# Equal edges merged across eight columns for the end of the edge list, in a graph and expert kernel

### Which function is being tuned?

```python
x = x + _L0_gnn_ref(_layernorm(x), basis, w_comp, bias, src, dst, edge_type_8)  # segment_sum(t[etype, src], dst)
x = x + _L0_ffn_ref(_layernorm(x)[None], router_w, w1, w2, w3)[0]               # top 2 of 8 experts
x = x + _L1_gnn_ref(_layernorm(x), edge_index, W_root, W_neigh, b)
x = x + _L1_ffn_ref(_layernorm(x)[None], router_w, w1, b1, w2, b2)[0]

def _L1_gnn_ref(X, edge_index, W_root, W_neigh, b):
    row, col = edge_index[0], edge_index[1]
    deg = segment_sum(ones, row, n)
    denom = maximum(deg, 1.0)[:, None]
    neigh_mean = segment_sum(X[col], row, n) / denom
    H = relu(X @ W_root + neigh_mean @ W_neigh + b)
    diffs = abs(H[row] - H[col]) ** 2.0
    return tanh(segment_sum(diffs, row, n) / denom)
```

### Which lines change?

For the columns 268 to 387, the batches are eight columns wide. A column is then compared with both halves of its batch: as before with its own four columns, and by one more matmul, `same_others`, with the other four. Matches in the half before it get a bias of ONE more, so that they drop the edge; ScalarE writes these counts to `other_same`, and VectorE adds them to the first ones. The 120 extra matmuls and activations are spread over the columns from 100 on, two for every five. The part of the list that is placed first ends at column 268 instead of 320. The dump area for dropped edges is eight columns wide.

```diff
+WIDE = (268, 388)
+OTHERS = WIDE[1] - WIDE[0]
+U8 = 2 * U
-LINK_PARTS = (0, 320, C)
+LINK_PARTS = (0, WIDE[0], C)
...
+        def others_by(k):
+            return min(max(-(-2 * (k - CG) // 5), 0), OTHERS)
+
+        def batches():
+            narrow = [(c, c + U) for c in range(0, C, U) if not WIDE[0] <= c < WIDE[1]]
+            return sorted(narrow + [(c, c + U8) for c in range(*WIDE, U8)])
...
             def add_links(batch):
-                if batch * U in LINK_PARTS:
-                    pool.wait_ge(links_known, LINK_PARTS.index(batch * U) + 1)
+                c0, c1 = batches()[batch]
+                if c0 in LINK_PARTS:
+                    pool.wait_ge(links_known, LINK_PARTS.index(c0) + 1)
                 if batch:
-                    pool.wait_ge(links_added, 16 * U * batch)
-                for k in range(batch * U, (batch + 1) * U):
+                    pool.wait_ge(links_added, 16 * c0)
+                for k in range(c0, c1):
...
             def count_same():
-                    act.wait_ge(same_mm, k + 1)
-                    same = ps[:, 4 + k % 3, :]
-                    act.activation(same, same, ACT.Relu, bias=code_of[:, 2:3],
-                                   accum_out=shared[:, k:k + 1]).then_inc(same_in, 1)
+                    count_equal(k + others_by(k), 2, shared[:, k:k + 1])
+                    for n in range(others_by(k), others_by(k + 1)):
+                        count_equal(k + 1 + n, 3 if n % U8 >= U else 2, other_same[:, n:n + 1])
+
+            def count_equal(m, bias, to):
+                act.wait_ge(same_mm, m + 1)
+                same = ps[:, 4 + m % 3, :]
+                act.activation(same, same, ACT.Relu, bias=code_of[:, bias:bias + 1], accum_out=to).then_inc(same_in, 1)
...
             def same_edges(k):
-                if k >= 3:
-                    pe.wait_ge(same_in, k - 2)
+                m = k + others_by(k)
+                if m >= 3:
+                    pe.wait_ge(same_in, m - 2)
-                to = ps[:, 4 + k % 3, :]
+                to = ps[:, 4 + m % 3, :]
...
+                for n in range(others_by(k), others_by(k + 1)):
+                    same_others(n, k + 1 + n)
+
+            def same_others(n, m):
+                pe.wait_ge(same_in, m - 2)
+                k, half = WIDE[0] + n, n % U8 // U
+                group, c, c0 = slice(k // CG * 32, k // CG * 32 + 32), k % CG, (k - k % U + (1 - 2 * half) * U) % CG
+                pe.matmul(ps[:, 4 + m % 3, :], codes[group, c * P:(c + 1) * P], codes[group, c0 * P:(c0 + U) * P],
+                          start=True, stop=True).then_inc(same_mm, 1)
...
             def place_links(n):
-                dve.wait_ge(same_in, CODED if n else cs.stop)
+                dve.wait_ge(same_in, CODED + OTHERS if n else cs.stop + others_by(cs.stop))
...
+                if n:
+                    then(dve.tensor_tensor(shared[:, slice(*WIDE)], shared[:, slice(*WIDE)], other_same, ALU.add))
...
-                then(dve.tensor_tensor(drop.rearrange("p (n u) -> p n u", u=U), drop.rearrange("p (n u) -> p n u", u=U),
-                                       over_n(dump[:, :], (cs.stop - cs.start) // U), ALU.mult))
+                for c0, c1, u in ((*WIDE, U8), (WIDE[1], C, U)) if n else ((0, WIDE[0], U),):
+                    of = place[:, c0:c1].bitcast(F32).rearrange("p (n u) -> p n u", u=u)
+                    then(dve.tensor_tensor(of, of, over_n(dump[:, 0:u], (c1 - c0) // u), ALU.mult))
...
+    ends = np.where((cols >= WIDE[0]) & (cols < WIDE[1]), WIDE[0] + ((cols - WIDE[0]) // U8 + 1) * U8, (cols // U + 1) * U)
...
-        "c_need": (16 * U * (np.arange(C) // U + 1)).astype(np.float32).reshape(1, C),
+        "c_need": (16 * ends).astype(np.float32).reshape(1, C),
```

More of the change, by code:

```diff
@@ L76 @@
 assert all(b - a <= PIECE for ends in (*CHUNKS, HALVES) for a, b in zip(ends, ends[1:]))
+assert WIDE[0] % U == 0 and C - WIDE[1] == U and all(a % U8 == 0 for a in (OTHERS, 3 * CG - WIDE[0])) and CG + 5 * OTHERS // 2 <= CODED
 assert T % TG == 0 and C % U == 0 and CG % U == 0 and CODED >= C and NP < 1 << BITS and A_SIZE + U * P < 1 << 24
@@ L85, in program @@
     sorted_edges = nc.dram_tensor("sorted_edges", [P * KS, 1], I32)
-    links = nc.dram_tensor("links", [A_SIZE + U * P, 1], F32)
+    links = nc.dram_tensor("links", [A_SIZE + U8 * P, 1], F32)
     results = nc.dram_tensor("results", [CM * P, D], F32)
@@ L119, in program @@
         ident_h, before_h = dedupe_h[:, 0:P], dedupe_h[:, P:]
-        code_of = sb("code_of", [P, 3])
+        code_of = sb("code_of", [P, 4])
         bit_of = sb("bit_of", [P, 1], I32)
-        dump = sb("dump", [P, U])
+        dump = sb("dump", [P, U8])
         link_at = sb("link_at", [P, C])
@@ L126, in program @@
         lg = lists[:, 0:4 * T * X].bitcast(F32).rearrange("p (i t e) -> p i t e", i=4, t=T)
+        other_same = gloc_i[:, 0:OTHERS].bitcast(F32)
         gloc = sb("gloc", [P, KS])
@@ L407, in _ @@
                              zeros.unsqueeze(1).to_broadcast([P, A_ROW // ZERO, ZERO])).then_inc(links_zeroed, 16)
-            sp.dma_start(links[A_SIZE:A_SIZE + U * P, :].rearrange("(p c) o -> p (c o)", p=P), zeros[:, 0:U]
+            sp.dma_start(links[A_SIZE:A_SIZE + U8 * P, :].rearrange("(p c) o -> p (c o)", p=P), zeros[:, 0:U8]
                          ).then_inc(links_zeroed, 16)
@@ L418, in _ @@
                 load_w13(0, "w1", e)
-            sp.wait_ge(same_in, CODED)
+            sp.wait_ge(same_in, CODED + OTHERS)
             for e in range(X):
@@ L570, in slots @@
                 if l == 0:
-                    for n in range(batch, C // U):
+                    for n in range(batch, len(batches())):
                         add_links(n)
@@ L1104, in _ @@
             edge_sums()
-            pe.wait_ge(same_in, CODED)
+            pe.wait_ge(same_in, CODED + OTHERS)
             for j in range(2):
@@ L1703 @@
                                  np.broadcast_to(i[:, None] + 1, (P, CM))], 1).astype(np.float16)
+    cols = np.arange(C)
+    ends = np.where((cols >= WIDE[0]) & (cols < WIDE[1]), WIDE[0] + ((cols - WIDE[0]) // U8 + 1) * U8, (cols // U + 1) * U)
     rw = np.stack([c("L0_ffn_router_w"), c("L1_ffn_router_w")])
@@ L1710 @@
                                     np.zeros((P, (U - 1) * P))], 1).astype(np.float16),
-        "c_codes": np.stack([64.0 / 2.0 ** bit, np.full(P, -32.0), np.full(P, 1.0 - EQUAL)], 1).astype(np.float32),
+        "c_codes": np.stack([64.0 / 2.0 ** bit, np.full(P, -32.0), np.full(P, 1.0 - EQUAL), np.full(P, 1.0 - EQUAL + ONE)], 1).astype(np.float32),
         "c_bits": (1 << bit).astype(np.int32).reshape(P, 1),
-        "c_dump": (A_SIZE + np.arange(U)[None, :] * P + i[:, None]).astype(np.float32),
-        "c_need": (16 * U * (np.arange(C) // U + 1)).astype(np.float32).reshape(1, C),
+        "c_dump": (A_SIZE + np.arange(U8)[None, :] * P + i[:, None]).astype(np.float32),
+        "c_need": (16 * ends).astype(np.float32).reshape(1, C),
         "src_t": by_column("src"), "dst_t": by_column("dst"),
```

### What did one profiled run look like?

One profiled execution on the slowest core, in us unless ns is written; L12 is line 12 of the kernel. 1 busy time (PEld: TensorE's weight loads), 2 busy tenths in 40 slices (PEclk: granted clock), 3 DMA queues, 4 the chain that ended last, 5 costly groups with the idle time before them and its releaser, 6 DMA issues.

```text
span 2576.6 us, 32752 instructions
## 1 busy us (share of the span) xinstructions
PE 2076.2 (81%) x9544; PEld 1220.2 (47%) x9545; DVE 1016.4 (39%) x2313; ACT 932.0 (36%) x2074; POOL 1387.5 (54%) x1151
## 2 busy tenths in 40 slices
PE   1999698999997559888888829988269999993993
PEld 0444333444433446656565615866124444442672
DVE  6899754444444631111111164001381222117234
ACT  4677366566665111111111104323262222221331
POOL 0288677777777668888888866566200000000672
PEclk9999789889998579999999959999689999996997
DMA  3664467774435542222222253766223333323235
GB/s 98 213 143 124 152 229 264 261 236 148 138 105 114 131 77 24 25 27 25 26 24 24 22 128 59 189 159 142 41 88 115 108 104 103 112 87 109 88 96 179
DMA packets 174622, 292.18 MB, mean 113 GB/s; under 512 B 76901, under 2 KB 117880, under 8 KB 170927
## 3 DMA queue, kind: packets, MB, share of 16 engines
q1 hardware_dynamic: 83759, 208.42, 25.7%
q0 software_dynamic: 90752, 82.34, 17.3%
HBM read 200.46 MB, written 92.08 MB: 114 GB/s over the span
## 4 chain that ended last, share of the span: by engine, by line
PE 41%; POOL 24%; DVE 12%; DMA 11%; issue 8%; ACT 2%; SPq 2%; DVEq 0%; POOLq 0%; ACTq 0%
POOL links L532 19%; PE ps L984 15%; PE ps L924 6%; DMA links<-shared,perm_pos 6%; PE ps L938 4%; PE ps L936 4%; DMA arena<-rel_table,gidx 3%; DVE arena L1259 3%; PE ps L1022 2%; PE ps L1040 2%; POOL results L551 2%; POOL hn L545 2%; PE ps L880 2%; DVE arena L1256 1%; DVE arena L1262 1%
## 5 line engine op out<-in xcount | busy, mean ns | idle before, releaser
L532 POOL DMA_INDIRECT links<-shared,perm_pos x392 | 621.4, 1585 | 234.0 <-DMA links<-shared,perm_pos 121.1
L520 POOL DMA_INDIRECT arena<-rel_table,gidx x416 | 405.4, 974 | 139.7 <-issue 85.9
L545 POOL DMA_INDIRECT hn<-hn_table,tok_rows x112 | 110.2, 984 | 595.1 <-DVEq L1563 550.7
L984 PE MATMUL ps<-arena 128*128 128x512 bf16 x1875 | 418.8, 379 | 12.8 <-DVE arena L1409 12.7
L669 ACT ACTIVATE ps<-ps,code_of 128x512 f32<-128x512 f32 x400 | 264.8, 662 | 197.4 <-PE ps L938 197.4
L746 ACT CAST arena<-arena 128x1024 f16<-128x1024 f32 (+4 forms) x150 | 161.9, 1080 | 452.2 <-PE ps L984 273.4
L924 PE MATMUL ps<-arena 128*128 128x256 f32 x832 | 279.3, 422 | 52.3 <-DMA arena<-rel_table,gidx 40.3
L1017 PE MATMUL ps<-arena,hn 128*128 x896 | 274.3, 459 | 29.5 <-issue 28.6
L964 PE MATMUL ps<-arena 128*128 128x257 bf16 (+1 forms) x1875 | 222.3, 279 | 86.8 <-ACT arena L746 85.9
L984 PEld LDWEIGHTS ps<-arena 128*128 128x128 f16 x1875 | 179.4, 97 | 233.4 <-DVE arena L1409 14.7
L1373 DVE TENSOR_TENSOR hn<-hn,ps 128x256 f32 x416 | 175.1, 421 | 274.9 <-PE ps L924 175.6
(11 more groups left out here) (238 smaller groups left out, 2494.7 us busy)
## 6 DMA issues: line engine op xcount, KB each, us to landing
links<-arena SPq DMA_DIRECT2D x25, 1600.0 KB, 6.9
rel_table<-arena SPq DMA_DIRECT2D x25, 1024.0 KB, 5.5
arena<-links SPq DMA_DIRECT2D x50, 512.0 KB, 4.4
arena<-links SPq DMA_DIRECT2D x25, 832.0 KB, 4.4
arena<-links SPq DMA_DIRECT2D x25, 768.0 KB, 4.3
arena<-in_w SPq DMA_DIRECT2D x32, 341.0 KB, 4.5
arena<-results SPq DMA_DIRECT2D x16, 640.0 KB, 9.4
arena<-links SPq DMA_DIRECT2D x25, 384.0 KB, 3.5
```

The source lines that it names most:

```text
L520: pool.indirect_dma_start(gath[k % (2 * GB)], None, rel_table[:, :], bass.IndirectOffsetOnAxis(ap=gidx[:, k:k + 1], axis=0),).then_inc(gat ...
L532: pool.indirect_dma_start(links[:, :], bass.IndirectOffsetOnAxis(ap=link_i[:, k:k + 1], axis=0), shared[:, k:k + 1], None, compute_op=ALU.add,
L984: last = pe.matmul(ps[:, n % 2, :], links_h[:, i % 2, (c - c0) * P:(c - c0 + 1) * P], parts[:, :, part, c, 0:D], start=(c == 0 and part == 0),
```

### What were the times without the change?

| what | before |
|---|---|
| median of 3 runs | 2580.55 us (2576.3 to 2580.87) |
| profiled execution | 2578.38 us, span 2576.6 us |
| TensorE busy (PE) | 2076.2 us, 81% |
| ScalarE busy (ACT) | 932.0 us, 36% |
| VectorE busy (DVE) | 1016.4 us, 39% |
| GpSimd busy (POOL) | 1387.5 us, 54% |
| adding DMAs of `add_links` | 392, 1585 ns mean, 621.4 us in all |
| granted TensorE clock, mean | 0.912 |

### Faster or slower?

Faster: a run takes 0.75% less time than it did.

The median went from 2579.88 us (nine runs, 2572.49 to 2582.19) to 2560.56 us (nine runs, 2544.82 to 2623.02): a ratio of 0.9925, with a 95% interval of 0.9907 to 0.9944. That is 19.3 us, or 0.75%, off. The run at 2623.02 us is left out of the ratio.

What follows compares the result with a forecast made beforehand. The prediction took GpSimd's gathers to pace the edge sums and the additions to end the chain after the first experts. Its terms, -40 + 15 + 1 = -24 us, gave 2556 us, range 2540 to 2572.

Steps and rivals of the forecast that it cites:

- What bounds the two stretches: GpSimd's gathers, one per 1.25 us, pace the edge sums; after the first experts, additions to the edge-count matrix end the chain.
- The landing waits: Additions after the first experts: each landing wait beyond the issues costs 2.67 us; fifteen fewer batches save 40 us.
- the second chunk of dense products: After the first experts: these products don't take the additions' place, so nearly all of the 40 us counts.
- The extra matmuls: Edge sums: 120 more matmuls on TensorE at 0.32 us each at full clock, 38 us.
- The room for them: Edge sums: TensorE's idle 22.6 us absorbs part of the extra matmuls; at perfect packing 16 us overflow.
- The later end of the edge sums: The edge sums end 15 us later, as an estimate, and all that follows moves with it.
- VectorE's added work: One more VectorE addition and the wider second part of the list cost about 1 us.
- The way to a slower time: Edge sums: TensorE held at lower clock, 65 us nearly in full; wide batches land later; about 2590 us, chance slower 0.08.

### Why was the prediction right, and which sizes were off?

The forecast was 2556 us, 24 us off; the median is 2560.56 us, 19.3 us off. The cause of the gain is that fifteen waits for additions to land fell away behind the first experts: wide batches alone, without the extra comparison, took 33.7 us off (ratio 0.9873). The cause of what was given back is the extra comparison in the edge sums, the stage in which TensorE sums the gathered messages of the first graph layer: alone it added 7 us (ratio 1.0024, 1.0011 to 1.0037), and the whole change took 12.6 us more than the wide batches alone on one chip (2552.58 against 2539.98 us).

- **What bounds the two stretches: right.** Before the change GpSimd's gathers, one per 1.25 us, set the pace of the edge sums, and TensorE at 1.07 us per round followed. The prediction let the extra work fill TensorE's idle time there and overflow it, and TensorE was then busy for 393.3 of 395 us.
- **The landing waits: 40 us forecast, 36 us measured in the first trace.** The prediction took each wait as 2.67 us, the period of a batch less its four issues. In GpSimd's timeline the idle time ahead of a batch averages 2.87 us before the change and 2.77 us after it, of which 0.30 us is the gap ahead of any issue: the wait is paid per batch, and a wide batch's is no longer than a narrow one's. The 4 us that are lacking lie elsewhere. GpSimd stops at two additions of this stretch, the 53rd and the 106th, without a wait that the profile shows. The 53rd began a batch before the change, so that the stop fell together with a landing wait; in the wide batches it stands in the middle. First before, then after:

```profile
1652.97 1.54 POOL L532 DMA_INDIRECT links<-shared,perm_pos  x1 [5.61 <-issue]
```

```profile
1636.92 1.54 POOL L547 DMA_INDIRECT links<-shared,perm_pos  x1 [4.06 <-issue]
```

- **That the second chunk of dense products would not take the additions' place at the end of the chain: right.** TensorE was idle for 24.5 us ahead of the last chunk, which waits for all additions, after the change, and 45.8 us before.
- **The extra matmuls: 0.32 us each was mis-sized.** At full clock one cost 0.52 us, because the gathered sum behind it took 0.63 instead of 0.43 us; 120 of them are 62 us, not 38. With each extra matmul moved ahead of its column's pair of comparing matmuls, and as many instructions on every engine, the kernel took 2543.5 us instead of 2552.6 us, so this cost was TensorE's and not ScalarE's.
- **The room for them: 22.6 us was mis-sized too.** That is TensorE's idle time at a clock of 0.93. At full clock 316 rounds of 1.07 us are 338 of the 395 us, which leaves 57 us, and the fuller TensorE did run at 0.99: it waited for a gather for over 0.3 us 18 times before the change and once after it. Five rounds with two extra matmuls are 5 x 1.07 + 2 x 0.52 = 6.39 us, 1.28 us a column, and the traces show 1.28 us; against the gathers' 1.25 us this lengthens the stage by some 8 us over 297 columns (an estimate from these figures). The two errors partly cancelled, so that the 15 us came near what was given back is in part luck.
- **The later end of the edge sums: 15 us forecast as an estimate, 2.7 and 15.8 us seen.** The two traced executions of the changed kernel ended the stage at 833.0 and 846.1 us, the kernel before at 830.3 us. With the wide batches alone the stage, with the same work as before, ended at 825.4 us, so one trace of either kind is not a size; by the medians the comparison cost between 7 and 12.6 us.
- **VectorE's added work: 1 us forecast without a row for it.** No run shows it by itself. From the end of the edge sums to the first wide batch the chain took 691.8 us, and 691.1 us before.
- **The way to a slower time did not come.** It needed TensorE held at the lower clock through the stage. A stretch of some 34 us at half clock did occur in one traced execution, against 7 us in the other, which is 27 / 2 = 13.5 us of lost work and so the 13.1 us between them, but the rest ran at full clock. The 2590 us named for it is less than its own terms make: 65 us more and 40 us less than 2580.55 us are about 2605 us.

Eight of the changed kernel's first nine executions spread over 25 us (2544.8 to 2569.7), those of before over 10 us. The two traced executions tell where one such difference lies: of 18.6 us, 13.1 us had arisen by the end of the edge sums, 1.1 us in the wide batches (266.2 and 267.3 us), and 4.3 us behind them. That all executions differ for the same reason is not shown: only these two were traced, nine of ten executions with the comparison alone lay within 7 us, and on the chip of the later runs the changed kernel spread over 13 us in four runs and the kernel before over 12 us in thirteen.

The Trainium skill, in "TensorEngine Tiling (Array Packing)", Key Properties, says that changing the tiling mode drains TensorE. The traces agree as far as they go: in the changed kernel the 128-row gathered sum took 0.63 us behind a 32-row matmul and 0.43 us behind a 128-row one. The same section says that different tiles can load weights and multiply in parallel; with the extra matmul moved ahead, two 32-row matmuls on different partition groups are recorded as starting at the same time, 645.07 us, in agreement.

The Trainium skill, in "DMA: Bandwidth & Descriptors", Anatomy of one DMA, puts most of the fixed time of a GpSimd-issued DMA into the receipt of the write, which does not grow with how much is sent. That waits were paid per batch here, 2.87 us of idle time ahead of four columns and 2.77 us ahead of eight, fits it.

### What carries over to other kernels?

Where batches of small DMAs wait for one another, count the landing waits, not the DMAs: halving the number of batches saved 36.1 us for fifteen dropped, 2.4 us each, and the saving can be read from the trace as the idle time ahead of a batch's first issue. An engine's room is its full-clock round against the pace of the engine it follows (57 us here, where TensorE then ran at 0.99), rather than its idle time at a mixed clock (22.6 us). Work put into an engine's idle time is free only while that engine still keeps up with the one that sets the pace, and it has to be priced with what it does to its neighbour in the queue: here its place behind the pair cost 0.52 us, and ahead of it next to nothing for 80 of 120 and 0.23 us for the rest. An engine filled to the last per cent can also hand on a slow stretch that its slack would have absorbed: one traced execution of the changed kernel lost 13 us so, while in the trace of the comparison alone, with TensorE as full, none came.

### What did the runs show of the hardware?

- A matmul on 32 partitions between 128-row ones kept the next weights from being loaded early: the load for the fp32 sum began with the sum itself (both at 602.47 us), where behind a 128-row matmul it began 0.22 us ahead of it (600.77 and 600.99 us), and the sum took 0.63 instead of 0.43 us. Two adjacent 32-row matmuls on different partition groups started together, and the second cost next to nothing (a round of 1.08 us with it, 1.07 us without); on the same group the second started 0.23 us later.
- TensorE's granted clock in the edge sums went with how rarely it waited. From 420 us to the end of the stage its timeline has 18 waits for a gather of over 0.3 us before the change, at a clock of 0.93, and 22 with the wide batches alone, at 0.94. It has one in each traced execution of the changed kernel, at 0.99 and 0.96, and none with the comparison alone, at 1.00. The single waits, 1.55 us before 430.8 us and 1.90 us before 440.7 us, were followed by the 1.2 GHz level for some 7 us in one execution and some 34 us in the other.
- GpSimd stopped for 4.06 us in the middle of a wide batch, at the 53rd addition of the stretch, without a wait that the profile shows; at the 53rd of the kernel before, where a batch begins, it was idle for 5.61 us.
